# Graph attention with residual norm: the sum over neighbours moved behind the next batch's first row tile

**Profile.** How to read it: one execution, slowest core, us unless ns; L and a number is a source line. 1 busy time by engine, 2 the same in 40 slices (tenths; PEclk the granted TensorE clock), 3 DMA queues, 4 the chain that set the end, 5 groups by cost and what they waited for, 6 DMA issues and landing times.

```text
span 1972.2 us, 27306 instructions
## 1 busy us (share of the span) xinstructions
PE 1895.2 (96%) x8208; PEld 1538.2 (78%) x8208; DVE 1616.3 (82%) x2799; ACT 1173.0 (59%) x1583; POOL 646.1 (33%) x650
## 2 busy tenths in 40 slices
PE   8999999999999999999999999999999999999993
PEld 7877787777877778877778877778777788777782
DVE  6878887888888888878888888888888888888875
ACT  6555665566655566655666655666655666555653
POOL 0232332333333233333334333333332343333343
PEclk9999999999999999999999999999999999999996
DMA  7454544445444545444454445454444554445531
GB/s 222 112 123 141 140 120 120 120 141 138 130 124 122 140 134 138 130 120 120 141 138 132 131 122 134 141 138 120 130 119 134 141 137 127 120 130 141 139 97 55
DMA packets 389488, 256.28 MB, mean 130 GB/s; under 512 B 338128, under 2 KB 338128, under 8 KB 389328
## 3 DMA queue, kind: packets, MB, share of 16 engines
q1 hardware_dynamic: 389456, 255.91, 47.0%
HBM read 105.91 MB, written 67.11 MB: 88 GB/s over the span
## 4 chain that ended last, share of the span: by engine, by line
PE 35%; DVE 21%; DMA 11%; issue 11%; POOL 10%; ACT 8%; SPq 3%; DVEq 1%; ACTq 0%; POOLq 0%
PE units L445 20%; PE units L469 15%; DMA turning<-turning 9%; ACT turning L527 5%; POOL rstd L355 4%; DVE xT_lo L665 4%; DVE wh_lo L688 3%; DVE prod L693 3%; POOL var_eps L352 3%; ACT wh_hi L575 2%; DMA x_sb<-in_x 2%; DVE seen L711 2%; SPq L245 2%; DVE stats L815 2%; POOL shift L361 1%
## 5 line engine op out<-in xcount | busy, mean ns | idle before, releaser
L445 PE MATMUL units<-w_hi,xT_hi 128*128 128x512 f32 x2048 | 798.3, 390 | 2.1 <-DVE w_lo L909 2.1
L445 PE MATMUL units<-w_hi,xT_lo 128*128 128x512 f32 x2048 | 798.2, 390 | 0.0
L445 PE MATMUL units<-w_lo,xT_hi 128*128 128x512 f32 x2048 | 798.2, 390 | 0.0
L445 PEld LDWEIGHTS units<-w_hi,xT_hi 128*128 128x128 f32 x2048 | 385.1, 188 | 82.8 <-DVE xT_lo L665 2.5
L445 PEld LDWEIGHTS units<-w_hi,xT_lo 128*128 128x128 f32 x2048 | 385.0, 188 | 80.7
L445 PEld LDWEIGHTS units<-w_lo,xT_hi 128*128 128x128 f32 x2048 | 385.1, 188 | 80.4
L469 PE MATMUL units<-wh_hi,adjT 128*128 128x512 f32 x1024 | 411.7, 402 | 36.7 <-DVE v_sb L796 20.9
L345 POOL TENSOR_TENSOR x_sb<-p_sb,x_sb 128x1024 f32<-128x1024 f32 x127 | 329.7, 2596 | 311.0 <-DVE p_sb L805 310.6
L469 PE MATMUL units<-wh_lo,adjT 128*128 128x512 f32 x1024 | 405.3, 396 | 0.0
L352 POOL TENSOR_TENSOR var_eps<-mean_var,eps 128x1 f32<-128x1 f32 x128 | 83.3, 650 | 962.8 <-DVE mean_var L826 962.8
L665 DVE TENSOR_TENSOR xT_lo<-x_joined,xT_hi 128x512 fp32r<-128x512 f32 x252 | 303.0, 1245 | 0.4
(11 more groups left out here) (55 smaller groups left out, 1366.4 us busy)
## 6 DMA issues: line engine op xcount, KB each, us to landing
x_sb<-in_x SPq DMA_DIRECT2D x128, 512.0 KB, 3.4
out<-x_sb SPq DMA_DIRECT2D x128, 512.0 KB, 2.6
adj_int<-in_adj SPq DMA_DIRECT2D x128, 256.0 KB, 2.8
v_sb<-in_W SPq DMA_DIRECT2D x8, 256.0 KB, 6.5
x_sb<-in_W SPq DMA_DIRECT2D x8, 256.0 KB, 7.1
adjT_b<-adj_b SPq DMA_TRANSPOSE x128, 2.5
turning<-turning SPq DMA_TRANSPOSE x126, 4.5
p_sb<-in_a SPq DMA_DIRECT2D x1, 1024.0 KB, 10.3
```

The lines of the kernel that those rows point to most:

```text
L445: mm = pe.matmul(bank, xs[:, t % 2, k, :], ws[:, k, cols(c)], start=(k == 0 and i == 0), stop=(k == K - 1 and i == 2))
```

**Old kernel.**

| | us |
|---|---|
| time, median of 3 (1970.17 to 1972.18) | 1971.22 |
| span of the profiled execution | 1972.2 |
| TensorE busy | 1895.2 |
| VectorE busy | 1616.3 |
| ScalarE busy | 1173.0 |
| GpSimd busy | 646.1 |
| from one matmul's start to the next, Wh (L445), in a steady stretch | 0.227 |
| the same, sum over neighbours (L469) | 0.233 |
| the first matmul of Wh starts at | 8.17 |
| the last matmul starts at | 1937.78 |
| GpSimd idle ahead of the reduction over partitions, and ahead of the flag behind it | 5.69 and 7.23 |

**Computes.**

```python
Wh = jnp.matmul(h, W)
Wh = Wh.reshape(B, N, H, F).transpose(0, 2, 1, 3)
Wh1 = jnp.matmul(Wh, a[:, :, :F, :])
Wh2 = jnp.matmul(Wh, a[:, :, F:, :])
e = jax.nn.leaky_relu(Wh1 + Wh2, negative_slope=ALPHA)
mask = (adj == 0)[:, None, :, :]
att = jnp.where(mask, NEG_INF, e)
att = jax.nn.softmax(att, axis=-1)
att = att * adj_weight[:, None, :, :]
h_prime = jnp.matmul(att, Wh)
h_prime = h_prime.transpose(0, 2, 1, 3).reshape(B, N, H * F)
return jax.nn.elu(h_prime)
...
x = _layernorm(x + _L0_gnn_ref(x, adj, adj, L0_gnn_W, L0_gnn_a), axis=-1)
```

**Change tried.** TensorE's order becomes: Wh of tile 0 of batch b, the four sums of batch b-1, Wh of tiles 1 to 3 of batch b. PSUM is four pairs of banks, and a tile is evacuated in one 1024-wide operation (before two of 512). x is loaded twice, once into a small stage for the transpose and once for the residual. The degrees come from ScalarE's accumulator as it reads the adjacency matrix, the squares from its pass over the transposed one; GpSimd sums their difference, and one matmul at the end adds it over the partitions (before: a largest size, and a GpSimd reduction over partitions). GpSimd does all four residuals of a batch and then the four groups of norm factors. `b` is a batch, `before` is 0 in the first, 1 in the second, 2 from the third on; `more` is false in the last. Added and kept lines of the parts that run in the steady state:

```diff
+    WH_PAIR = (0, 2, 3, 1)
+    AGG_PAIR = (1, 2, 3, 1)
+
+    TURN_PAIR = (1, 2)
...
+        pairs = ctx.enter_context(nc.psum_tensor("pairs", [P, 4, D], F32))
...
+            def turn_x(b, t):
+                n = 4 * b + t
+                count(sp, n - 1, n - 2)
+                sp.wait_ge(a_in, 16)
+                sp.wait_ge(planes_done, n - 1)
+                if not (isinstance(b, int) and n == 2):
+                    sp.wait_ge(joined, n - 2)
+                sp.dma_start_transpose(xT_planes.rearrange("p (m i) -> p m i", i=P), x_planes).then_inc(xT_in, 16)
+            def turn_adj(b, t, before):
+                n = 4 * b + t
+                count(sp, n + 1, n - 1)
+                sp.wait_ge(a_in, 16)
+                sp.wait_ge(adj_read, n + 1)
+                if before > 0 or t > 1:
+                    sp.wait_ge(adjT_done, n - 1)
                 sp.dma_start_transpose(adjT_b[:, t % 2, :, :], adj_b[:, t % 2, :]).then_inc(adjT_in[t % 2], 16)
+            def batch(b, s, before, more):
+                turn_x(b, 2)
+                if more:
+                    load_next_stage(b + 1, 0, 4 * b + 1)
+                turn_adj(b, 0, before)
+                load_next_adj(b, 2)
+                turn_adj(b, 1, before)
+                load_next_adj(b, 3)
+                turn_x(b, 3)
+                if more:
+                    load_next_stage(b + 1, 1, 4 * b + 2)
+                turn_adj(b, 2, before)
+                if more:
+                    load_next_adj(b + 1, 0)
+                if before > 0:
+                    store_y(b - 1, 0)
+                    store_y(b - 1, 1)
+                turn_adj(b, 3, before)
+                if more:
+                    load_next_adj(b + 1, 1)
+                if before > 0:
+                    store_y(b - 1, 2)
+                    store_y(b - 1, 3)
+                load_next_x(b, 0, before)
+                load_next_x(b, 1, before)
+                if more:
+                    turn_x(b + 1, 0)
+                    load_next_stage(b + 1, 2, 4 * b + 3)
+                load_next_x(b, 2, before)
+                load_next_x(b, 3, before)
+                if more:
+                    turn_x(b + 1, 1)
+                    load_next_stage(b + 1, 3, 4 * b + 4)
...
+            def count_excess(b, s, before):
+                pool.wait_ge(adjT_done, 4 * b + T)
+                if before > 0:
+                    pool.wait_ge(excess_sum_done, b)
+                pool.tensor_tensor(excess[:, :], squares[:, s, :], deg[:, s, :], ALU.subtract
+                                   ).then_inc(excess_done, 1)
+                pool.wait_ge(excess_done, b + 1)
+                pool.tensor_tensor(excess_all[:, :], excess_all[:, :], excess[:, :], ALU.add
+                                   ).then_inc(excess_sum_done, 1)
+            def batch(b, s, before, more):
+                if before > 0:
+                    count_excess(b - 1, 1 - s, before - 1)
                     for t in range(T):
+                        residual(b - 1, t)
+                    for t in range(T):
+                        norm_factors(b - 1, t)
...
+            def wh_tile(b, t, before):
+                n = 4 * b + t
+                pe.wait_ge(xT_lo_done, n + 1)
+                if before > 0:
+                    if t == 0:
+                        pe.wait_ge(prod_done, n - T + 1)
+                    else:
+                        pe.wait_ge(v_done, n - T + 1)
                 for c in range(C):
+                    bank = pairs[:, WH_PAIR[t], cols(c)]
+                    for k in range(K):
+                        if before == 0 and t == 0:
+                            pe.wait_ge(w_lo_done, K * c + k + 1)
+                        for i, (xs, ws) in enumerate(((xT_hi, w_hi), (xT_hi, w_lo), (xT_lo, w_hi))):
+                            mm = pe.matmul(bank, xs[:, t % 2, k, :], ws[:, k, cols(c)],
+                                           start=(k == 0 and i == 0), stop=(k == K - 1 and i == 2))
+                    if before == 0 and t == 0 and c == 0:
+                        turn_x(1)
+                mm.then_inc(wh_summed, 1)
+            def agg_tile(b, t):
+                n = 4 * b + t
+                if t == 0:
+                    pe.wait_ge(prod_done, 4 * b + T)
+                elif t == T - 1:
+                    pe.wait_ge(v_done, n - T + 2)
+                pe.wait_ge(adjT_done, n + 1)
+                for c in range(C):
+                    bank = pairs[:, AGG_PAIR[t], cols(c)]
+                    for j in range(T):
+                        if t == 0 and c == 0:
+                            pe.wait_ge(wh_lo_done, 4 * b + j + 1)
+                        for i, wh in enumerate((wh_hi, wh_lo)):
+                            mm = pe.matmul(bank, adjT[:, t, j, :], wh[:, j, cols(c)],
+                                           start=(j == 0 and i == 0), stop=(j == T - 1 and i == 1))
+                mm.then_inc(agg_summed, 1)
+            def batch(b, s, before, more):
+                wh_tile(b, 0, before)
+                if before > 0:
+                    for t in range(T):
+                        agg_tile(b - 1, t)
+                for t in range(1, T):
+                    wh_tile(b, t, before)
...
+            def keep_adj(b, s, t, before):
+                act.wait_ge(adjT_in[t % 2], 16 * (2 * b + t // 2 + 1))
+                if before > 0 and t == 0:
+                    act.wait_ge(agg_summed, 4 * b)
+                act.activation(adjT[:, t, :, :], adjT_b[:, t % 2, :, :], ACT.Square, accum_out=squares[:, s, t:t + 1]
+                               ).then_inc(adjT_done, 1)
...
+            def batch(b, s, before, more):
+                if before > 0:
+                    split_wh(b - 1, 3, before - 1, WH_PAIR[3])
+                split_x(b, 1, before == 0)
+                part_planes(b, 2, before)
+                read_adj(b, s, 0, before)
+                if before > 0:
+                    raise_powers(b - 1)
+                read_adj(b, s, 1, before)
+                if before > 0:
+                    exp_v(b - 1, 0, before - 1)
+                split_x(b, 2, False)
+                if before > 0:
+                    exp_v(b - 1, 1, before - 1)
+                part_planes(b, 3, before)
+                if before > 0:
+                    exp_v(b - 1, 2, before - 1)
+                    exp_v(b - 1, 3, before - 1)
+                split_wh(b, 0, before, WH_PAIR[0])
+                keep_adj(b, s, 0, before)
+                read_adj(b, s, 2, before)
+                if before > 0:
+                    norm(b - 1, 0)
+                    norm(b - 1, 1)
+                split_wh(b, 1, before, WH_PAIR[1])
+                split_x(b, 3, False)
+                keep_adj(b, s, 1, before)
+                read_adj(b, s, 3, before)
+                if before > 0:
+                    norm(b - 1, 2)
+                    norm(b - 1, 3)
+                if more:
+                    part_planes(b + 1, 0, 1)
+                split_wh(b, 2, before, WH_PAIR[2])
+                keep_adj(b, s, 2, before)
+                if more:
+                    split_x(b + 1, 0, False)
+                    part_planes(b + 1, 1, 1)
+                keep_adj(b, s, 3, before)
...
+            def split_wh(b, t, pair):
+                n = 4 * b + t
+                dve.wait_ge(wh_hi_done, n + 1)
+                dve.tensor_tensor(wh_lo[:, t, :], pairs[:, pair, :], wh_hi[:, t, :].bitcast(F32), ALU.subtract
+                                  ).then_inc(wh_lo_done, 1)
+            def weigh(b, t, before, pair):
+                n = 4 * b + t
                 if before > 0 or t > 0:
+                    dve.wait_ge(e_done, n)
+                dve.tensor_tensor(heads(prod[:, :]), heads(pairs[:, pair, :]), a_sum[:, :, :], ALU.mult
+                                  ).then_inc(prod_done, 1)
+            def score(b, t):
+                dve.wait_ge(prod_done, 4 * b + t + 1)
+                dve.tensor_reduce(e_row[:, t, :], heads(prod[:, :]), AX.X, ALU.add).then_inc(e_done, 1)
...
+            def batch(b, s, before, more):
+                p = b - 1
+                if before > 0:
+                    split_wh(p, 3, WH_PAIR[3])
+                    join(b, 1)
+                    weigh(p, 3, before - 1, WH_PAIR[3])
+                split_x(b, 1, before == 0)
+                if before > 0:
+                    score(p, 3)
+                    coefs(p, 1 - s, before - 1)
+                    scale(p, 0, before - 1, AGG_PAIR[0])
+                join(b, 2)
+                if before > 0:
+                    scale(p, 1, before - 1, AGG_PAIR[1])
+                    elu(p, 0)
+                split_x(b, 2, False)
+                if before > 0:
+                    scale(p, 2, before - 1, AGG_PAIR[2])
+                    elu(p, 1)
+                    scale(p, 3, before - 1, AGG_PAIR[3])
+                    elu(p, 2)
+                split_wh(b, 0, WH_PAIR[0])
+                weigh(b, 0, before, WH_PAIR[0])
```

(237 more changed lines are left out.)

688 lines of the change are left out of this document (201 added, 487 removed).

**Effect.** Change in run time: +11.9%.

The changed kernel takes 2206.39 us (median of 4, 2203.87 to 2208.35) where the kernel before takes 1971.31 us: a ratio of 1.119, interval 1.1175 to 1.1206, or 235 us more. The profiled execution spans 2205.6 us.

A forecast was written before the change was run, and what follows sets the result against it. TensorE needs 58.5 us a batch, but a chain through the engines' orders was taken to set some 66 us. Thirty batches at 1980 us, 56 ahead, 80 for the last batch and 19 for the end make 2135 us, range 2020 to 2190.

The forecast's parts named there:

- first tile of Wh: Start of the chain on TensorE: the first tile's matmuls of a batch, forecast at 10.9 us.
- the four sums: TensorE's four sums over neighbours after the first tile: 14.9 us, ending 25.8 us after the batch's first matmul.
- scaling, two exponentials, evacuation of tile 0: After the sums: scaling, two exponential passes and the evacuation of tile 0, forecast at 5 us.
- five passes, statistics, join: Next in the chain: five 1024-wide VectorE passes with the statistics of two rows and a join, about 9 us.
- factors and norms of rows 0 and 1: Rows 0 and 1 go through GpSimd's factors and a norm, forecast at about 4.5 us.
- evacuation of tile 1, two passes: Evacuation of tile 1, standing behind the preceding norm, and two VectorE passes: 3.7 us.
- factors and norms of rows 2 and 3: Factors and norm of rows 2 and 3, ahead of parting the next batch's planes on ScalarE: 5 us.
- transpose: Transpose of the next batch's first tile, after ScalarE parts its planes: 4.7 us.
- hops: Allowance between the chain's steps, raising its sum from 64.6 to some 66 us.
- the end: The kernel's end: it loses the 12.9 us of GpSimd's reduction over partitions; 19 us forecast for it.
- The way to the other side: ScalarE and VectorE run ahead, norms are ready before evacuations, TensorE never waits: 1910 us; chance of faster 0.17.
- The rival, the double load: The experiments' rival: x's second load, 67 MB more, crowds transfers and transposes hold TensorE up; no chance given.

**Why the prediction missed, and what it had right.**

The prediction: 2135 us, 2020 to 2190, slower with a chance of 0.81. Measured: 2206.4 us. The direction and the chain held in the main, two terms of the sum were too small, one wait was left out, and the range did not hold the time. The kernel stood at 1971.3 us before.

**The main cause of the slowdown.** In the changed kernel TensorE's first tile of batch b+1 waits for a transpose that stands behind the last norms of batch b-1, twice: on ScalarE, where the planes are parted behind those norms, and in the DMA queue, where the transpose stands behind stores that wait for them. With both moved ahead of the norms of rows 2 and 3, and nothing else changed, the kernel took 1941.4 us in place of 2206.4. With the planes alone moved it took 2206.0 us, with the transpose alone moved in the queue 2099.6. So 107 of the 265 us come back as soon as two loads of x are no longer issued just ahead of that transpose, and the other 158 only when it no longer stands behind the norms in either program.

**The steps of the chain**, as forecast and as the chain of waits of the changed kernel shows them (in brackets the trace's time at the end of the step, the first starting at 1010.21; the forecast's round 1.4 us for hops between engines are spread over the steps in the measured column; the end of the sums is taken at the start of the last scaling, which the chain of waits does not pass, as told below the table):

| step | forecast us | measured us |
|---|---|---|
| first tile of Wh | 10.9 | 13.7 |
| the four sums, to the last scaling (1038.47) | 14.9 | 14.5 |
| scaling, two exponentials, evacuation of tile 0 (1043.83) | 5 | 5.4 |
| five passes, statistics, join (to 1052.25) | 9 | 8.4 |
| factors and norms of rows 0 and 1 (to 1056.37) | 4.5 | 4.1 |
| evacuation of tile 1, two passes (to 1059.76) | 3.7 | 3.4 |
| factors and norms of rows 2 and 3 (to 1064.73) | 5 | 5.0 |
| planes (to 1066.70) | 1.9 | 2.0 |
| transpose (to 1073.70) | 4.7 | 7.0 |
| join, two passes, subtraction (to 1078.45) | 5 | 4.8 |
| hops | 1.4 | |
| a batch | 66 | 68.2 |

**The step that was mis-sized first: TensorE's speed in the first tile.** I took the spacing of the busy kernel before, 0.227 us, for a tile that stands behind a gap of my own forecasting (7.5 us: a batch of 66 us against 58.5 us of TensorE's work). The changed kernel shows a granted clock of 0.80 in that tile, with starts 0.43 us apart in its first part. With 28 useless matmuls in the gap the clock was 1.00, the tile took 11.1 us, and the kernel 2142.1. The Trainium skill, "TensorE: Matmul & The Clock Gate", Part 1: The HAM clock gate, says that "the default state is throttled, and activity releases the throttle", at 1.2 GHz throttled and 2.4 GHz released. The trace agrees, with starts 0.43 us apart behind the gap and 0.227 later.

**The second: the transpose.** I took the 4.65 us of the chain before. It took 7.0 us behind two loads of x just issued; with those loads issued behind it, or cut to an eighth, 4.3 us. These two runs came down by 107 and 101 us, not by 2.7 x 30 = 80, since the shorter gap also shortened the slow first tile by 0.9 us.

**A wait that was left out: GpSimd's residual.** I had each exponential follow its scaling. The exponential of row tile 3 writes the buffer of row tile 1, though, so it waits until GpSimd has added that tile's residual. In the changed kernel that addition ends at 1040.64 us and the exponential starts at 1040.73, while its scaling was done at 1039.69. So the chain of waits leaves the sums after two of their four tiles and comes back by GpSimd, 1.0 us late. The two terms concerned still came out near their size (14.5 against 14.9, 5.4 against 5), and that was luck: the sums' matmuls started 0.227 us apart and not the 0.233 of the kernel before, and the round 5 us left room for most of the wait.

Together the slow first tile and the transpose add 2.8 + 2.3 us; the separate 1.4 us for hops was not needed, and the other steps came out 1.4 us shorter in sum. That leaves 2.3 us a batch, or 69 us of the 71 that were missing. Over the whole kernel, 56 + 1980 + 99 us were forecast for what stands ahead of the second batch, the thirty batches and the rest; the trace has 57.3 + 2045.7 + 102.6.

**What was right.** That the batch's length is set by a chain from one batch's start to the next, through GpSimd's factors and ScalarE's norms, and not by any engine's load; the five steps from the scaling to the factors and norms of rows 2 and 3, each within 0.6 us; and the end, where 12.9 us of GpSimd's reduction over partitions were forecast to go and 13 us went.

**The way to the other side.** With no wait of TensorE I had priced the kernel at 1910 to 1915 us. The sum itself is 7 us short: 1971 less 36 for the waits hidden and 12.9 at the end is 1922. With the norms of rows 2 and 3 out of the transpose's way 1941 us were measured, at 59.3 us a batch in mean where the kernel before has 60.3. So the moved sum over neighbours was not the fault. The change is worth 1.0 us a batch there, near the 1.2 us that I gave it, but 0.4 us of it is the closer spacing of the sums' matmuls. TensorE still waits some 1 us a batch for the low part of tile 3 (30.9 us in all in that kernel), which comes behind the norms of rows 0 and 1.

**The rival, the double load.** It costs about 100 us, as the run with the second load cut to an eighth shows (2105.3 us), but that run is still 133 us over the kernel before, and as much (107 us) came back with every byte loaded and one transpose issued earlier. The transpose that then stood behind the loads took 6.75 us in place of 4.45, and TensorE did not wait for its tile.

**What to carry to other kernels.**

When work of three batches is interleaved, follow one batch's start to the next through every engine's program order and through the DMA queue, and add the steps: if the sum is over the bound engine's work, it sets the time however idle the engines are. The first operation of the next batch belongs ahead of the last ones of the previous, in every in-order program that carries it: here, freed in ScalarE's program but not in the DMA queue, it gained nothing. Follow the buffers too, since an operation can wait for the reader of the tile that lay there two tiles before. A forecast gap of several us on TensorE has to be priced with the slow matmuls behind it. And a batch's length is better read as the mean of many than from one.

**What the runs showed of the hardware.**

- TensorE's clock fell to its lower level over an idle gap of 6.2 us and cost 2.6 to 2.8 us in the next 48 matmuls; with the gap shortened by the faster transpose (in the run with the transpose moved ahead in the queue, 3.8 to 4.5 us from start to start), the same 48 took 12.8 us in the batch shown. Gaps of the same length did not all cost the same there: from the first start to the 48th it was 12.1 to 12.4 us in 25 of 31 batches, 10.8 us in four and 13.6 us in two. Where TensorE waits 1 us, the next starts are 0.23 us apart.
- One transpose of a 128 x 2048 tile of 16-bit numbers took 4.3 us with no load of x issued just ahead of it and 6.9 to 7.1 us with two, though in the changed kernel the packets took only 53.8% of the DMA engines' span.
- The matmuls of the sums started 0.233 us apart before and 0.227 after, as those of Wh do in both. The runs don't tell why; at 2048 matmuls it is some 13 us.
- VectorE's pass over `p_sb` and `v_sb` went from a mean of 1226 ns to 1654 ns: where it overlaps GpSimd's residual, which is 63 of 128 times in the changed kernel, it took 2.1 us (median), elsewhere 1.22 us. The pass over `xT_lo` took 1.22 us beside the residual too. The runs don't tell why the two differ.
